# The start of a sequence-mixing and feed-forward kernel: two visits scored together, a third behind them, nine zero products

### What does this kernel compute?

```python
s = clip(hidden_states @ Ws, -32, 32)        # scores, 1024 columns: 16 heads x 64 slots
z = cumlogsumexp(s, axis=time)               # running sum of exp(s)
g = exp(z_before - z); p = exp(s - z)
# per token: hk = hk * g + k x p, ok = q . hk; hv likewise with v
hidden = silu(x @ W1.T) * (x @ W3.T)
out = fwht(hidden) @ W2.T
```

### What does the change do?

- The token columns of pieces 0 and 1 are laid out anew in memory (`x_lead`), in four parts of 128 KB. Each is loaded just ahead of the quarter of WS that it meets, with a semaphore of its own, and the first two visits are scored together, six products for each quarter.
- The token columns of piece 2 (`x_third`) follow, and its 12 score products come right behind, into a bank of their own. The packs of X 0, 1 and 2 then carry only their second half (512 columns). X 3 is loaded and split ahead of the rest of X 1.
- The mask has a semaphore of its own. The identity, triangle and Hadamard constants and the norm weights are loaded behind three packs instead of one, and waited for later.
- W2's first slice is asked for after visit 0's exponential and not before it; its butterflies come one visit later, and a slice's low parts are taken ahead of the next butterflies.
- Nine products of zeros, not four, run before the first scores.

```diff
-AT_START = [("X", 1), ("X", 0)]
-AFTER_VISIT = {0: [("X", 2)], 1: [("X", 3), ("WS", 1, 0)], 2: [("WS", 1, 1)], ...
+LEAD, THIRD = 2, 2
+AT_START = [("X", 0)]
+AFTER_VISIT = {0: [("X", 3), ("X", 1)], 1: [("X", 2), ("WS", 1, 0)], 2: [("WS", 1, 1)], ...
-WARM_UP = 4
+WARM_UP = 9
-BY_DVE = 1
-FIRST_PARTS = 1 + KT
+FIRST_PARTS = 2 * KT + 1
+SLICE_FROM = [1] + [SLICE_VISITS * s for s in range(1, W2_SLICES)]
...
-    r = i % SLICE_VISITS
-    at = {0: [], LEVELS - 1: [LEVELS - 2, LEVELS - 1]}.get(i, [r - 1]) if i < SLICE_VISITS else [r]
+    sl = max(s for s in range(W2_SLICES) if i >= SLICE_FROM[s] or s == 0)
+    r = i - SLICE_FROM[sl]
+    at = [r] if sl else {1: [0], 2: [1], 3: [LEVELS - 2, LEVELS - 1]}.get(r, [])
...
 (sync)
+                if k in (STAGES - 1, STAGES):
+                    sp.wait_ge(first_ready, FIRST_PARTS - STAGES + k)
                 if k >= STAGES:
-                    if k - STAGES < BY_DVE:
-                        sp.wait_ge(first_ready, FIRST_PARTS + k - STAGES + 1)
-                    else:
-                        sp.wait_ge(pack_ready, pack_count(*PACKS[k - STAGES]))
+                    sp.wait_ge(pack_ready, pack_count(*PACKS[k - STAGES]))
...
-            sp.dma_start(x_first, x_pre[0][:, 0:D]).then_inc(x_first_in, 16)
             for k in range(KT):
+                sp.dma_start(x_first[:, k], x_lead[k].rearrange("p (c t) -> p c t", c=LEAD)).then_inc(x_first_in[k], 16)
                 sp.dma_start(ws_first[:, k, :], ws[0, k // 2][:, k % 2 * HALF:(k % 2 + 1) * HALF]).then_inc(ws_first_in[k], 16)
-            for name in PACKS[:BY_DVE]:
+            sp.dma_start(x_third, x_pre[THIRD][:, 0:D]).then_inc(x_third_in, 16)
+            sp.dma_start(mask_col[:, :], masked).then_inc(mask_in, 16)
+            for name in PACKS[:STAGES - 1]:
                 load(name)
-            sp.dma_start(mask_col[:, :], masked).then_inc(cst_in, 16)
             sp.dma_start(cst[:, :, :], consts.rearrange("p (a c) -> p a c", a=3)).then_inc(cst_in, 16)
             sp.dma_start(gwc[:, :], gw).then_inc(cst_in, 16)
-            for name in PACKS[BY_DVE:]:
+            for name in PACKS[STAGES - 1:]:
                 load(name)
 (scalar)
-            act.wait_ge(x_first_in, 16)
-            act.activation(parts(("X", 0))[0][:, 0:D], x_first, ACT.Copy).then_inc(first_hi_ready, 1)
             for k in range(KT):
+                act.wait_ge(x_first_in[k], 16)
+                act.activation(lead_parts(k)[0], x_first[:, k], ACT.Copy).then_inc(first_hi_ready, 1)
                 act.wait_ge(ws_first_in[k], 16)
                 act.activation(ws_hi[:, 0, k, :], ws_first[:, k, :], ACT.Copy).then_inc(first_hi_ready, 1)
-            split_high(*AT_START[:BY_DVE])
-            act.dma_start(fly[0], w2t[0]).then_inc(slice_in, 16)
-            split_high(*AT_START[BY_DVE:])
-            act.wait_ge(cst_in, 48)
+            act.wait_ge(x_third_in, 16)
+            act.activation(columns(("X", THIRD), 0, D)[0], x_third, ACT.Copy).then_inc(first_hi_ready, 1)
+            split_high(*AT_START)
+            act.wait_ge(mask_in, 16)
...
                 split_high(*AFTER_VISIT.get(i, []))
+                if i == 0:
+                    act.dma_start(fly[0], w2t[0]).then_inc(slice_in, 16)
                 if i == 1:
+                    act.wait_ge(cst_in, 32)
                     act.activation(had_r, had, ACT.Copy).then_inc(had_ready, 1)
 (tensor, first_scores; third_scores is the old second_scores for piece 2)
+                def high(c, k):
+                    pe.matmul(score_bank(c), lead_parts(k)[0][:, c], ws_hi[:, 0, k, :], start=(k == 0), stop=False)
...
                 for k in range(KT):
-                    pe.wait_ge(first_hi_ready, 2 + k)
-                    pe.matmul(bank[0][:, :], tokens[0][k], ws_hi[:, 0, k, :], start=(k == 0), stop=False)
-                    if k == 0:
-                        pe.wait_ge(first_ready, 1)
-                    pe.matmul(bank[0][:, :], tokens[1][k], ws_hi[:, 0, k, :], start=False, stop=False)
+                    pe.wait_ge(first_hi_ready, 2 * k + 2)
+                    for c in range(LEAD):
+                        high(c, k)
+                    pe.wait_ge(first_ready, 2 * k + 1)
+                    for c in range(LEAD):
+                        low_tokens(c, k)
                     if k:
-                        with_lower_weights(k - 1)
-                with_lower_weights(KT - 1).then_inc(pre_s_done, 1)
+                        pe.wait_ge(first_ready, 2 * k)
+                        for c in range(LEAD):
+                            low_weights(c, k - 1)
+                pe.wait_ge(first_ready, 2 * KT)
+                for c in range(LEAD):
+                    low_weights(c, KT - 1).then_inc(pre_s_done, 1)
...
             warm_up()
             first_scores()
+            third_scores()
...
             for i in range(VISITS):
-                if i <= TWO_AHEAD:
+                if i == 1:
+                    scores(THIRD + 1)
+                if i == TWO_AHEAD:
                     scores(i + 1)
                 if i >= TWO_AHEAD:
                     scores(i + 2)
```

More of the change, by code:

```diff
@@ L156 @@
 HOMED = FFN_PACKS[1:1 + AT_HOME]
-AT_START = [("X", 1), ("X", 0)]
-AFTER_VISIT = {0: [("X", 2)], 1: [("X", 3), ("WS", 1, 0)], 2: [("WS", 1, 1)], 9: [("XO", 0)], 10: [("XO", 1)],
+LEAD, THIRD = 2, 2
+AT_START = [("X", 0)]
+AFTER_VISIT = {0: [("X", 3), ("X", 1)], 1: [("X", 2), ("WS", 1, 0)], 2: [("WS", 1, 1)], 9: [("XO", 0)], 10: [("XO", 1)],
                13: [("X", 10)], 14: [("X", 11)], 17: [("KV", 0, 0)], 19: [("KV", 0, 1)],
@@ L205 @@
 PACK_AT = {name: k for k, name in enumerate(PACKS)}
-WARM_UP = 4
+WARM_UP = 9
 TWO_AHEAD = 3
-BY_DVE = 1
-FIRST_PARTS = 1 + KT
+FIRST_PARTS = 2 * KT + 1
 assert len(PACKS) == len(PACK_AT) == 2 + NPRE + 2 + 8 * NG + len(FFN_PACKS)
 def pack_count(*name):
-    return PACK_AT[name] + 1 - BY_DVE
+    return PACK_AT[name] + 1
 SLICE_VISITS = VISITS // W2_SLICES
 LEVELS = 4
+SLICE_FROM = [1] + [SLICE_VISITS * s for s in range(1, W2_SLICES)]
 def visit(i):
@@ L228, in levels_of, with program @@
 def levels_of(i):
-    r = i % SLICE_VISITS
-    at = {0: [], LEVELS - 1: [LEVELS - 2, LEVELS - 1]}.get(i, [r - 1]) if i < SLICE_VISITS else [r]
-    return [(level, e) for level in at for e in range(2) if level < LEVELS and r < LEVELS]
+    sl = max(s for s in range(W2_SLICES) if i >= SLICE_FROM[s] or s == 0)
+    r = i - SLICE_FROM[sl]
+    at = [r] if sl else {1: [0], 2: [1], 3: [LEVELS - 2, LEVELS - 1]}.get(r, [])
+    return [(sl, level, e) for level in at for e in range(2) if 0 <= level < LEVELS and r < LEVELS]
 def had_slice(i, r):
-    return [i // SLICE_VISITS] if i >= 0 and i % SLICE_VISITS == r else []
-def program(nc, consts, masked, gw, x_pre, x_own, x_tok, ws, wq, wkv, wg, wo, w1, w3, w2t, w2f, out):
+    return [s for s in range(W2_SLICES) if i - SLICE_FROM[s] == r]
+def program(nc, consts, masked, gw, x_lead, x_pre, x_own, x_tok, ws, wq, wkv, wg, wo, w1, w3, w2t, w2f, out):
     with ExitStack() as ctx:
@@ L284, in program @@
         e_hi, e_lo = ([t[:, HALF * j:HALF * (j + 1)] for j in range(2)] for t in (part_hi, part_lo))
-        x_first, ws_first = stage[PACK_AT["X", 0]][:, 0:D], rows
+        ws_first = rows
+        x_first = stage[STAGES - 1][:, :].rearrange("p (k c t) -> p k c t", k=KT, c=LEAD)
+        x_third = stage[0][:, 0:D]
+        assert PACK_AT["X", 0] == 0 and PACK_AT["X", THIRD] == STAGES - 1
         g_hi, g_lo = (t[:, :].rearrange("p (k m) -> p k m", k=KT) for t in (part_hi, part_lo))
@@ L320, in fly_parts, with lead_parts, score_bank @@
             return [t[:, at, j % 2 * 512:j % 2 * 512 + 512] for t in (pack_hi, pack_lo)]
+        def lead_parts(k):
+            return [t[:, 0:LEAD, k * P:(k + 1) * P] for t in (pack_hi, pack_lo)]
+        def score_bank(i):
+            return (bk_t if i == THIRD else bank[i % 2])[:, :]
         def gate_bank(j):
@@ L327, in up_bank @@
             return (four[1], bk_u, four[3])[j] if j < EARLY else (bk_u, bank[1])[j % 2]
-        cst_in, x_first_in, rows_in = sem("cst_in"), sem("x_first_in"), sem("rows_in")
+        mask_in, cst_in, x_third_in, rows_in = (sem(n) for n in ("mask_in", "cst_in", "x_third_in", "rows_in"))
+        x_first_in = [sem(f"x_first_in{k}") for k in range(KT)]
         ws_first_in = [sem(f"ws_first_in{k}") for k in range(KT)]
@@ L395, in span @@
         def span(name):
-            return slice(D, 2 * D) if name == ("X", 0) else slice(0, PACK)
+            return slice(D, 2 * D) if name[0] == "X" and name[1] <= THIRD else slice(0, PACK)
         def columns(name, first, count):
@@ L493, in _ @@
             pool.memset(minus_half[:, :], -0.5).then_inc(half_set, 1)
-            pool.wait_ge(pack_ready, PACK_AT[AFTER_VISITS[0]] - BY_DVE)
+            pool.wait_ge(pack_ready, PACK_AT[AFTER_VISITS[0]])
             split_low(*AFTER_VISITS)
@@ L745, in _ @@
                 dve.memset(t, 0.0).then_inc(zeroed, 1)
-            dve.wait_ge(first_hi_ready, 1)
```

(77 more changed lines are left out.)

### Where does the old version spend its time?

How to read it: one execution, slowest core, us unless ns; L and a number is a source line. 1 busy time by engine, 2 the same in 40 slices (tenths; PEclk the granted TensorE clock), 3 DMA queues, 4 the chain that set the end, 5 groups by cost and what they waited for, 6 DMA issues and landing times.

```text
span 614.3 us, 8324 instructions; the slowest of 8 cores (612.8 to 614.5 us)
## 1 busy us (share of the span) xinstructions
PE 601.2 (98%) x3236; PEld 508.4 (83%) x3236; DVE 383.2 (62%) x661; ACT 253.8 (41%) x428; POOL 177.6 (29%) x135
## 2 busy tenths in 40 slices
PE   6999999999999999999999999999999999999996
PEld 4788888888888888888888888888887988888885
DVE  3898979797865656466773667736678542333334
ACT  4556643535423342535424355243634351333311
POOL 0000000000103350637415365334832661444301
PEclk8999999999999999999999999999999999999999
DMA  8736342330440330202122021301320432430001
GB/s 227 231 102 207 107 151 85 103 103 1 143 132 1 103 91 13 69 1 70 67 71 67 4 68 35 103 27 43 107 67 3 136 121 85 102 103 34 1 0 69
DMA packets 22134, 50.02 MB, mean 81 GB/s; under 512 B 1744, under 2 KB 10064, under 8 KB 21456
## 3 DMA queue, kind: packets, MB, share of 16 engines
q1 hardware_dynamic: 13264, 41.10, 21.9%
q10 hardware_dynamic: 8832, 8.39, 4.3%
HBM read 44.24 MB, written 5.24 MB: 81 GB/s over the span
## 4 chain that ended last, share of the span: by engine, by line
PE 94%; DVE 3%; DMA 1%; SPq 1%; issue 0%; ACT 0%; POOLq 0%; POOL 0%; DVEq 0%
PE bank L56 15%; PE bank L58 14%; PE bank L57 14%; PE bank L1278 5%; PE bk_ab L56 3%; PE bk_ab L58 3%; PE bk_ab L57 3%; PE bank L1283 2%; PE bk_ov L1330 2%; PE bk_ok L1452 2%; PE bk_ov L58 2%; PE bk_ov L57 2%; PE bk_ov L56 2%; PE bk_ab L1348 2%; PE bk_ok L56 2%; PE bk_ok L57 2%
## 5 line engine op out<-in xcount | busy, mean ns | idle before, releaser
L490 POOL TENSOR_TENSOR pack_lo<-stage,pack_hi 128x1024 fp32r<-128x1024 f32 x49 | 116.3, 2398 | 301.7 <-ACT pack_hi L546 280.7
L546 ACT ACTIVATE pack_hi<-stage 128x1024 fp32r<-128x1024 f32 x66 | 67.1, 1048 | 30.5 <-PE bk_ov L58 28.2
L56 PE MATMUL bank<-pack_hi,x_hi 128*128 128x512 f32 x124 | 52.9, 426 | 0.0
L58 PE MATMUL bank<-pack_hi,x_lo 128*128 128x512 f32 x124 | 48.9, 394 | 0.0
L57 PE MATMUL bank<-pack_lo,x_hi 128*128 128x512 f32 x124 | 48.6, 392 | 0.0
L56 PE MATMUL bank<-x_hi,pack_hi 128*128 128x512 f32 x116 | 45.5, 392 | 0.0
L58 PE MATMUL bank<-x_hi,pack_lo 128*128 128x512 f32 x116 | 45.2, 390 | 0.0
L57 PE MATMUL bank<-x_lo,pack_hi 128*128 128x512 f32 x116 | 45.2, 389 | 0.0
L766 DVE TENSOR_TENSOR proj<-proj 128x1024 f32<-128x1024 f32 x32 | 37.7, 1220 | 0.0
L56 PE MATMUL bank<-ws_hi,pack_hi 128*128 128x512 f32 x88 | 34.3, 390 | 0.0
L58 PE MATMUL bank<-ws_hi,pack_lo 128*128 128x512 f32 x88 | 34.3, 390 | 0.0
(11 more groups left out here) (329 smaller groups left out, 1625.9 us busy)
## 6 DMA issues: line engine op xcount, KB each, us to landing
stage<-w SPq DMA_DIRECT2D x16, 512.0 KB, 3.9
stage<-wkv SPq DMA_DIRECT2D x12, 512.0 KB, 3.7
stage<-x_pre SPq DMA_DIRECT2D x11, 512.0 KB, 4.4
proj<-w2t ACTq DMA_DIRECT2D x4, 1024.0 KB, 6.3
w2f<-rows ACTq DMA_DIRECT2D x4, 1024.0 KB, 5.6
stage<-wg SPq DMA_DIRECT2D x8, 512.0 KB, 3.2
stage<-wo SPq DMA_DIRECT2D x8, 512.0 KB, 4.0
stage<-w2f SPq DMA_DIRECT2D x8, 512.0 KB, 3.8
```

The source lines that it names most:

```text
L56: pe.matmul(out, a_hi, b_hi, start=(start and n == 0), stop=False)
L58: last = pe.matmul(out, a_lo, b_hi, start=False, stop=(stop and n == len(terms) - 1))
L490: pool.tensor_tensor(lo[:, at], stage_of(name)[0][:, at], hi[:, at], ALU.subtract).then_inc(pack_ready, 1)
L546: act.activation(parts(name)[0][:, span(name)], raw[:, span(name)], ACT.Copy).then_inc(pack_hi_ready, 1)
```

### What were the times without the change?

| | before |
|---|---|
| median of 3 runs (lowest to highest) | 617.4 us (616.88 to 617.52) |
| time of the profiled execution | 616.61 us |
| its span, slowest core (all cores) | 614.3 us on the page, 614.5 in the trace's answers (612.8 to 614.5) |
| TensorE busy | 601.2 us, 98% |
| VectorE busy | 383.2 us, 62% |
| ScalarE busy | 253.8 us, 41% |
| GpSimd busy | 177.6 us, 29% |
| chain of waits that ended last | TensorE 94%, VectorE 3%, DMA 1% |

### What happened to the run time?

Run time stayed within half a per cent, down by 0.35%.

| | before | after |
|---|---|---|
| median of 6 runs | 617.46 us (616.77 to 618.06) | 615.26 us (lowest 614.15) |
| ratio to the kernel before, 95% interval | | 0.9965 (0.9954 to 0.9976) |
| profiled execution, its slowest core's span | 616.61 us, 614.5 us | 615.71 us, 613.7 us |
| spans of the 8 cores in it | 612.8 to 614.5 us | 609.7 to 613.7 us |
| sums of visit 0 start, mean of the cores (range) | 16.46 us (15.42 to 17.10) | 17.42 us (15.86 to 19.24) |

The account below looks back on a forecast made before the run. TensorE was taken to set the time nearly everywhere. Gains of 2.8 us (12 products in the wait) and 1.0 us (visit 2's wait), less 0.6 us, made 3.2 us: 617.4 to 614.2 us, between 612.8 and 616.0.

Parts of the forecast that it names:

- this step: Start: the third visit's 12 score products fit into TensorE's wait before the first sums, worth 2.8 us.
- The second term: Before visit 2's sums: TensorE's 0.99 us wait for VectorE behind two butterflies goes, as they move one visit later; 1.0 us.
- The step that failed: Visit 0: clipped as early as before, at 14.02 us; its low part at 16.37 us again releases sums near 17.1 us.
- this deduction: Visit 2: 0.6 us off, its sums due near 25.2 us, exponential behind a weight load, VectorE nearly full until 50 us.
- the forecast's risk: Start: TensorE's rate might not rise before the scores, so zero products end at 9.7 us and hold them back.
- the forecast's 8: Start: the nine zero products end near 8 us, with TensorE rising to full rate during them.
- The rival of the forecast: Start: rate stays low, 24 products at 0.43 us end at 20 us, not 14; about 619 us; slower given 0.05.

### Why was the prediction right in its direction and 1 us too large?

The kernel was forecast to go from 617.4 to 614.2 us, between 612.8 and 616.0; it went to 615.26 us, a ratio of 0.9965 (0.9954 to 0.9976).

**The main cause of the gain is the third visit's 12 score products, which run in the time between the first scores and the first sums, when TensorE has nothing else.** With these products moved behind the first sums and nothing else changed, the kernel took 1.0034 of the time of before (1.0023 to 1.0046) instead of 0.9965, that is 4.3 us more. The forecast put 2.8 us on this step. The products themselves are 2.7 us; the other 1.6 us, read from core 3 in the same run, are what an unfilled wait costs besides: after 4.99 us without work the granted clock fell to its lower level, and the 12 sums behind took 4.35 us instead of 2.72.

**The second term, 1.0 us for the wait before visit 2's sums, came as forecast.** In the kernel before TensorE waited 0.95 to 1.01 us there on every core for VectorE, which did two butterflies first; in the kernel after no core waits there. The butterflies come one visit later. This is read from the traces: no run moved the butterflies alone, nor the joint scoring of the first two visits, so their share is argued and not shown by itself.

**The step that failed was that the first sums would start near 17.1 us as before.** The forecast took this from one core, core 3, the slowest of the kernel before. They start at 17.42 us in the mean of the cores instead of 16.46, and from 15.86 to 19.24 us instead of 15.42 to 17.10. Over the mean of the cores the account closes: 0.96 us later at the first sums, 2.7 us for the 12 products and 1.0 us for the wait make 2.7 us, and 2.63 us were measured where the core's own tokens begin. But the metric is the slowest core of each execution. Over the executions counted the cores ended 2.8 us earlier in the mean and the slowest 2.2 us earlier, so 0.6 us of the missing 1.0 us is that the cores now differ more. Core 5, the slowest in the profiled execution, started the first sums at 19.24 us, since the third piece's tokens were split only at 13.92 us and piece 0's second half at 16.55 us, and visit 0's exponential stood behind both in ScalarE's order. It came to the own tokens' scores 0.7 us earlier than the slowest core of the kernel before, but 0.9 us later than core 5 itself did there, while core 3 came 5.0 us earlier than before. The forecast read the landings of the old order of loads and carried them over to a new one. It had also taken off 0.6 us, for an exponential behind the weight load and a full VectorE. No wait came at visit 2's sums; what came were two short waits for VectorE on core 5, 0.24 us at 32.01 us and 0.38 us at 47.69 us, and one of 0.42 us on core 1. That this deduction brought the sum nearer to the measured gain is in good part luck: most of what was missing lay in the later first sums.

**The late landings come from the way in which the first two visits' tokens are loaded.** With these tokens in two loads of 256 KB and 2 KB rows instead of four of 128 KB and 1 KB rows, DMA moved 307 GB/s instead of 149 between 10 and 12 us in the mean of the cores (415 instead of 90 on core 5), the first sums started at 16.44 to 16.89 us on all eight cores, and the own tokens' scores started 3.4 us earlier than before. The ratio was 0.9954 (0.9936 to 0.9973): 2.8 us faster than before, near what was forecast, though that interval reaches over that of the kernel after; the landings, and not the time, show the cause. Which it is, short rows, many loads or their order, is open. That the first reads of x_pre are slow was tried and fell: with a small early load from it the third piece's tokens were split at 15.14 us on core 5, not earlier than the 13.92 us without it.

**The full rate of TensorE at the first scores, on which the forecast's risk was put, hardly matters here.** Nine zero products end at 6.9 us (core 3) and 7.3 us (core 5), near the forecast's 8, and the scores run at full rate as forecast. But with four zero products the kernel after took 0.9967 of the time of before (0.9954 to 0.9979), the same: on the slowest core (3) the low rate lasted only until 11.6 us, and TensorE still waited 1.64 us before the first sums. And nine zero products in the kernel before changed nothing (0.9996, 0.9988 to 1.0005). The rival of the forecast, 619 us if the rate stayed low through all 24 products, did not come about. It was priced as if the low rate lasted until 20 us and as if nothing behind it had slack. With four zero products neither was so; nine at the low rate throughout were seen in no run.

**Another order of ScalarE's work did not hide the late loads.** With visit 0's exponential put ahead of piece 0's split, the first sums started by 17.94 us on every core, but the next load waits for that split to free its buffer, landed at 24.20 instead of 21.51 us on core 2, and held visit 2's sums by up to 1.31 us. The kernel got slower, 1.0028 (1.0006 to 1.005), that is 3.9 us more than the kernel after; the trace explains 0.6 us of them. The rest is open: it lies in executions that were not profiled, in which one to three cores had a lower mean granted clock.

### What carries over to other kernels?

Where the tuned engine must wait for a chain of other engines, put independent products into that wait: here they cost nothing, and kept the wait from lowering the clock for what came behind. When a change moves loads about, take their landings on all cores as the open term, not as given: ask what each new landing holds up in the order of the engine that splits it, and read the slowest core, since a gain in the mean of the cores counts only as far as the last of them has it. A warm-up of zeros gains only where the end of the first real products sets the time; if what comes behind them waits for something else, the time saved turns into idle time.

### What did the runs show of the hardware?

- Three kernels that read much the same data in another order and in other pieces differed twofold in what DMA moved between 10 and 12 us, in the mean of the cores of one execution each: 149 GB/s with four loads of 1 KB rows ahead, 344 in the kernel before, 307 with two loads of 2 KB rows. On core 5 it was 90, 359 and 415.
- A wait of 4.99 us cost TensorE another 1.6 us by the clock: products started 0.43 us apart after it instead of 0.23. The shortest wait there, 2.76 us on core 4, was followed by 12 products in 5.29 us instead of 2.72.
- The granted clock of a trace can read too high at a kernel's start: on core 3 of the kernel before it reads 1.00 from 8.67 to 13.10 us, while products start 0.43 us apart, as they do on core 2, where it reads 0.50. The rate there is read from the distance of the products.
- With four zero products, ended at 4.87 us, and scores from 7.21 us on, the granted clock was high for the first of these scores and low from about 8 to 11.6 us (core 3): it fell while the scores already ran, and not in the pause.
